# A graph network's last pass takes each message's target number as a float out of the message load

### What does this kernel compute?

```python
h = jnp.maximum(_layernorm(x, axis=-1), 0.0)
edge_feat = jnp.concatenate([h[row], h[col]], axis=-1)
g = jax.nn.gelu(edge_feat @ mlp_w1 + mlp_b1, approximate=False)
edge_weight = jax.nn.sigmoid(g @ mlp_w2 + mlp_b2)[:, 0]
# loops of weight 1 are appended to row, col and edge_weight: row_f, col_f, ew_f
deg = jax.ops.segment_sum(ew_f, col_f, num_segments=n)
dinv = jnp.where(deg > 0, jax.lax.rsqrt(deg), 0.0)
norm = dinv[row_f] * ew_f * dinv[col_f]
msg = (h @ conv_w)[row_f] * norm[:, None]
out = x + jax.ops.segment_sum(msg, col_f, num_segments=n) + conv_b
```

### Which lines change?

The row by target is laid out anew: 64 words for the edge network come first, one is left unused, three small numbers stand at words 65 to 67, the target number last of them, and the 128 words of the message follow; the row keeps its 196 words. The target pass loads 129 words for each edge, the target number and the message, instead of 128. POOL and ACT take the target number as a float from that load, so ACT's copy of the numbers (`dest`), its signal and its buffer go. POOL and ACT now wait for the message load where they waited for the copy, and the distances no longer wait for POOL's matrices of three groups before. In the send pass ACT and DVE each write their part of a row with two copies instead of one, since the three numbers lie between. The weights pass reads as many words as before, from other places in the row.

```diff
@@ -24,8 +24,7 @@
 
 SRC_1, SRC_HI, DST_LO, DST, DROW = 65, 66, 67, 68, 69
 META = 5
-T_META = 4
-T_DST = 2
+T_META, T_DST, T_X = 65, 67, 68
 
 
 class Plan:
@@ -70,7 +69,8 @@
     c.LAST = nb - 1
     c.AGW = AGW = 2 * d
     c.ZW = ZW = d + 1
-    c.TW = TW = T_META + hid + d
+    assert hid < T_META
+    c.TW = TW = T_X + d
 
 
     c.rows_s = nc.dram_tensor("rows_by_source", [pl.dump[0] + G * P, attr], f32).ap()
@@ -1376,10 +1376,11 @@
                         q = at.slot(4)
 
                         wait(act, sent[q], at.uses(4, 0, -1) * (16 * G))
-                        a.activation(msg[:, q, :, 0:T_META - 1], c.meta[:, at.tiles(), :], ACT.Copy)
+                        a.activation(msg[:, q, :, T_META:T_X], c.meta[:, at.tiles(), :], ACT.Copy)
                         a.activation(want[:, q, :], c.where[:, at.tiles()], ACT.Copy)
                         act.wait_ge(x_ready, at.g(1))
-                        a.activation(msg[:, q, HALF:G, T_META:TW], ps_x[at.slot(2)][:, HALF:G, 0:W], ACT.Copy).then_inc(high_ready, 1)
+                        a.activation(msg[:, q, HALF:G, 0:hid], ps_x[at.slot(2)][:, HALF:G, 0:hid], ACT.Copy)
+                        a.activation(msg[:, q, HALF:G, T_X:TW], ps_x[at.slot(2)][:, HALF:G, hid:W], ACT.Copy).then_inc(high_ready, 1)
 
                 act.wait_ge(cleared, 1)
                 run_groups(act, groups, 2, body)
@@ -1398,9 +1399,10 @@
                         dve.wait_ge(x_ready, at.g(1))
 
                         wait(dve, sent[q], at.uses(4, 0, -1) * (16 * G))
-                        v.tensor_copy(msg[:, q, 0:HALF, T_META:TW], ps_x[at.slot(2)][:, 0:HALF, 0:W]).then_inc(low_ready, 1)
-
-                v.memset(msg[:, :, :, 0:T_META], 0.0).then_inc(cleared, 1)
+                        v.tensor_copy(msg[:, q, 0:HALF, 0:hid], ps_x[at.slot(2)][:, 0:HALF, 0:hid])
+                        v.tensor_copy(msg[:, q, 0:HALF, T_X:TW], ps_x[at.slot(2)][:, 0:HALF, hid:W]).then_inc(low_ready, 1)
+
+                v.memset(msg[:, :, :, hid:T_X], 0.0).then_inc(cleared, 1)
                 run_groups(dve, groups, 3, body)
 
             @block.tensor
@@ -1461,7 +1463,7 @@
     assert UNIT[1] == G
     UNROLL, BATCH, ROWS, LOW = 16, 4, 8, 2
     TAIL = (groups - 1) // BATCH * BATCH + 2 * BATCH - groups
-    RW = T_META + hid
+    RW = T_X
     with Scope(nc, "weights") as s:
         row = s.sb("row", [P, ROWS, G, RW])
         hot = s.sb("hot", [P, UNROLL, G, P], bf16)
@@ -1526,7 +1528,7 @@
                 def body(at):
                     if at.has(3):
                         act.wait_ge(row_in[at.slot(ROWS, 3)], at.uses(ROWS, 3) * 16)
-                        a.activation(c.tmeta[:, at.tiles(3), :], row[:, at.slot(ROWS, 3), :, 0:3], ACT.Copy).then_inc(fields_ready, 1)
+                        a.activation(c.tmeta[:, at.tiles(3), :], row[:, at.slot(ROWS, 3), :, T_META:T_X], ACT.Copy).then_inc(fields_ready, 1)
                     if at.has(1):
                         t = at.slot(2, 1)
                         act.wait_ge(p_ready, at.g(2))
@@ -1628,7 +1630,7 @@
                     pe.wait_ge(hot_t_ready, at.g(ahead + 1))
 
                     wait(pe, gelu_ready, at.g(ahead + 1 - 2))
-                    t_.matmul(ps_p[t], c.ident[:, :], row[:, at.slot(ROWS, ahead), :, T_META:RW], start=True, stop=False)
+                    t_.matmul(ps_p[t], c.ident[:, :], row[:, at.slot(ROWS, ahead), :, 0:hid], start=True, stop=False)
                     for j in range(G):
                         for k in range(3):
                             last = t_.matmul(ps_p[t][:, j, :], hot_t[:, t, j * P:(j + 1) * P],
@@ -1734,12 +1736,11 @@
     LOW = 2
     assert UNIT[1] == G
     with Scope(nc, "target") as s:
-        msg = s.sb("msg", [P, 4, G, d])
+        msg = s.sb("msg", [P, 4, G, TW - T_DST])
         line = s.sb("line", [P, 4, G * P], bf16)
         hot_t = s.sb("hot_t", [P, 2, G * P], bf16)
         hot = s.sb("hot", [P, 4, G, P])
         apart = s.sb("apart", [P, 2, G - LOW, P])
-        dest = s.sb("dest", [P, 4, G])
         same = s.sb("same", [P, 2, G, nb], bf16)
         chosen = s.sb("chosen", [P, 2, G, nb])
         factor = s.sb("factor", [P, 2, G])
@@ -1748,9 +1749,9 @@
         ps_sum = [s.bank(f"ps_sum{u}") for u in range(2)]
         msg_in = [s.sem(f"msg_in{q}") for q in range(4)]
         line_in = [s.sem(f"line_in{q}") for q in range(4)]
-        (dest_ready, apart_ready, pool_step, hot_t_ready, u_ready, low_ready, high_ready, same_ready, chosen_ready, factor_ready,
+        (apart_ready, pool_step, hot_t_ready, u_ready, low_ready, high_ready, same_ready, chosen_ready, factor_ready,
          weight_ready, sums_ready, added) = s.sems(
-            "dest_ready apart_ready pool_step hot_t_ready u_ready low_ready high_ready same_ready chosen_ready factor_ready "
+            "apart_ready pool_step hot_t_ready u_ready low_ready high_ready same_ready chosen_ready factor_ready "
             "weight_ready sums_ready added")
         lines = c.src_rows.rearrange("(g r) e -> g (r e)", r=G)
 
@@ -1767,7 +1768,7 @@
                         q = at.slot(4)
 
                         wait(sp, sums_ready, at.g(1 - 4))
-                        sp.dma_start(msg[:, q, :, :], target_rows(c.rows_d[0:pl.rows[1], :], at, T_META + hid, TW)).then_inc(msg_in[q], 16)
+                        sp.dma_start(msg[:, q, :, :], target_rows(c.rows_d[0:pl.rows[1], :], at, T_DST, TW)).then_inc(msg_in[q], 16)
 
                 run_groups(sp, groups, 4, body)
 
@@ -1777,13 +1778,13 @@
 
                 def body(at):
                     q = at.slot(4)
-                    pool.wait_ge(dest_ready, at.g(1))
+                    pool.wait_ge(msg_in[q], at.uses(4) * 16)
                     pool.wait_ge(weight_ready, at.g(1))
 
                     wait(pool, sums_ready, at.g(1 - 4))
                     pool.sem_inc(pool_step, 1)
                     for j in range(LOW):
-                        last = g_.tensor_scalar(hot[:, q, j, :], c.iota[:, :], dest[:, q, j:j + 1], weight[:, q, 0, j:j + 1],
+                        last = g_.tensor_scalar(hot[:, q, j, :], c.iota[:, :], msg[:, q, j, 0:1], weight[:, q, 0, j:j + 1],
                                                 ALU.is_equal, ALU.mult)
                     last.then_inc(low_ready, 1)
 
@@ -1795,14 +1796,12 @@
 
                 def distances(at, ahead):
                     q = at.slot(4, ahead)
-
-                    wait(act, low_ready, at.g(ahead + 1 - 4))
+                    act.wait_ge(msg_in[q], at.uses(4, ahead) * 16)
+
                     wait(act, high_ready, at.g(ahead + 1 - 2))
-                    a.activation(dest[:, q, :], c.tmeta[:, at.tiles(ahead), T_DST], ACT.Copy).then_inc(dest_ready, 1)
-                    act.wait_ge(dest_ready, at.g(ahead + 1))
                     for j in range(LOW, G):
                         last = a.activation(apart[:, at.slot(2, ahead), j - LOW, :], c.iota[:, :], ACT.Abs,
-                                            bias=dest[:, q, j:j + 1], scale=-1.0)
+                                            bias=msg[:, q, j, 0:1], scale=-1.0)
                     last.then_inc(apart_ready, 1)
 
                 def body(at):
@@ -1917,7 +1916,7 @@
 
                         wait(pe, added, at.g(2 - 2))
                         for j in range(G):
-                            last = t_.matmul(ps_sum[t][:, 0:d], hot[:, q, j, :], msg[:, q, j, :], start=(j == 0), stop=(j == G - 1))
+                            last = t_.matmul(ps_sum[t][:, 0:d], hot[:, q, j, :], msg[:, q, j, 1:1 + d], start=(j == 0), stop=(j == G - 1))
                         last.then_inc(sums_ready, 1)
 
                 run_groups(pe, groups, 5, body)
```

### What does the profiler show before the change?

The page is one execution under the profiler, slowest core; times in us unless marked ns, Lnnn a source line. Parts: engine busy times, 40 slices in busy tenths (PEclk is TensorE's granted clock), DMA queues, the critical chain, the costliest instruction groups (busy, mean ns, idle before and its releaser), DMA issues. The chain is left out here.

```text
span 8670.7 us, 194488 instructions
## 1 busy us (share of the span) xinstructions
PE 4983.3 (57%) x44832; PEld 4148.8 (48%) x44833; DVE 5234.4 (60%) x18608; ACT 3812.9 (44%) x11245; POOL 6235.7 (72%) x6844
## 2 busy tenths in 40 slices
PE   0222222222388888888874544445554488878887
PEld 0111111111277777777763444444444466657776
DVE  6666666666677777777766222222222377778888
ACT  3000000000277777777762222222222355558887
POOL 0777777777377777777762777777777766669998
PEclk9999999999999999999996555555555588889999
DMA  4222222222153333333350222222222233338887
GB/s 154 56 57 56 57 56 57 56 57 56 43 172 81 81 81 81 81 81 81 81 76 20 79 80 79 79 80 79 80 79 79 81 72 71 73 70 209 207 207 196
DMA packets 904036, 762.90 MB, mean 88 GB/s; under 512 B 352948, under 2 KB 810867, under 8 KB 903988
## 3 DMA queue, kind: packets, MB, share of 16 engines
q1 hardware_dynamic: 692698, 392.17, 18.2%
q0 software_dynamic: 188224, 341.43, 13.5%
q10 hardware_dynamic: 23066, 28.74, 1.0%
HBM read 479.93 MB, written 281.95 MB: 88 GB/s over the span
## 5 line engine op out<-in xcount | busy, mean ns | idle before, releaser
L1357 POOL DMA_INDIRECT rows_by_target<-send_msg,send_want x1708 | 1640.2, 960 | 666.3 <-issue 519.1
L1022 POOL DMA_INDIRECT layer_bt<-table_b,layer_row x1708 | 1619.1, 948 | 649.8 <-issue 514.0
L592 POOL DMA_INDIRECT rows_by_source<-sort_edge,sort_row_i x1612 | 1563.6, 970 | 686.9 <-issue 479.1
L1421 PE MATMUL send_ps_x<-lut_x,send_hot_t 128*128 x5124 | 896.5, 364 | 1065.0 <-ACT send_msg L1382 1051.6
L1421 PEld LDWEIGHTS send_ps_x<-lut_x,send_hot_t 128*128 128x128 bf16 x5124 | 685.9, 139 | 1230.1 <-issue 1176.7
L1401 DVE COPY send_msg<-send_ps_x 128x384 f32<-128x384 f32 x427 | 238.0, 557 | 1598.9 <-DMA rows_by_target<-send_msg,send_want 1598.9
L553 PE MATMUL sort_pre<-sort_hot,earlier_b 128*128 128x392 bf16 x403 | 204.2, 507 | 1536.2 <-DVE sort_hot L491 1536.2
L1203 PE MATMUL layer_ps_ag<-lut,layer_hot_t 128*128 x5124 | 871.1, 277 | 312.4 <-DVE layer_prod L1113 305.6
L573 ACT ACTIVATE sort_edge<-sort_lo 128x12 f32 (+1 forms) x403 | 87.5, 217 | 1919.0 <-DMA sort_edge<-edge_attr 1873.5
L1786 POOL TENSOR_SCALAR target_hot<-iota,target_dest,target_weight 128x128 f32<-128x128 f32 x902 | 784.1, 877 | 104.1 <-DVE target_weight L1874 97.2
L553 PEld LDWEIGHTS sort_pre<-sort_hot,earlier_b 128*128 128x128 bf16 x403 | 41.9, 104 | 1621.3 <-DVE sort_hot L491 830.8
(11 more groups left out here) (237 smaller groups left out, 13401.0 us busy)
## 6 DMA issues: line engine op xcount, KB each, us to landing
target_msg<-rows_by_target SPq DMA_DIRECT2D x451, 256.0 KB, 3.8
weights_row<-rows_by_target SPq DMA_DIRECT2D x451, 136.0 KB, 2.6
layer_row<-rows_by_source SPq DMA_DIRECT2D x427, 140.0 KB
target_line<-sources_by_target SPq DMA_DIRECT2D x451, 128.0 KB, 3.4
sort_edge<-edge_attr SPq DMA_DIRECT2D x402, 140.0 KB, 2.4
layer_bt<-table_b,layer_row POOLq DMA_INDIRECT x1708
rows_by_target<-send_msg,send_want POOLq DMA_INDIRECT x1708, 2.4
rows_by_source<-sort_edge,sort_row_i POOLq DMA_INDIRECT x1612, 2.3
```

The source lines that it names most:

```text
L592: nc.gpsimd.indirect_dma_start(c.rows_s[:, :], bass.IndirectOffsetOnAxis(row_i[:, q, 0, j:j + 1], 0), edge[:, q, j, :], None).then_inc(edg ...
L1022: nc.gpsimd.indirect_dma_start(bt[:, q, j, :], None, c.tab_b[0:pl.n, :], bass.IndirectOffsetOnAxis(row_i[:, q, j, DST:DST + 1], 0)).then_i ...
L1357: nc.gpsimd.indirect_dma_start(c.rows_d[:, :], bass.IndirectOffsetOnAxis(want[:, q, j:j + 1], 0), msg[:, q, j, :], None).then_inc(sent[q], 16)
L1421: last = t_.matmul(ps_x[t][:, j, 0:W], hot_t[:, t, j * P:(j + 1) * P], c.lut_x[:, bass.ds(blocks[j // UNIT[0]] * (3 * W) + k * W, W)], sta ...
```

### What were the times without the change?

| what | value |
|---|---|
| time, median of 3 | 8676.89 us (8665.29 to 8678.0) |
| profiled execution: its own time, and the span of its trace | 8672.47 us, 8670.7 us |
| busy over the span: POOL, DVE, PE, ACT | 72%, 60%, 57%, 44% |
| target pass, steady part 7800 to 8600 us: POOL, ACT, DVE, PE busy | 733, 708, 664, 646 of 800 us |
| the same part: share of the DMA engines, granted TensorE clock | 0.82, 1.00 |
| ACT copies of target numbers (L1801), whole pass | 438 recorded, 90.3 us |
| POOL matrices of the target pass (L1786), whole pass | 902, 784.1 us, mean 877 ns |
| POOL scatters of the send pass (L1357), 427 groups: busy, idle before them | 1640.2 us, 666.3 us |

### What happened to the run time?

The kernel now needs 1.5% more time.

The changed kernel takes 8800.61 us (median; 8790.3 to 8802.79) against 8672.69 us for the kernel before (median of four executions): 1.0148 times, 95% interval 1.0136 to 1.0161, or 128 us more.

What follows compares the result with a forecast made beforehand. VectorE was taken to set the old pace, 1.90 us a group, and a loop around the message load the new one, 2.26; 451 groups losing 0.36 us each make 162 us, so 8838 us, between 8765 and 8915.

Steps and rivals of the forecast that it cites:

- The copy alone buys nothing: Target pass: taking the 0.24 us copy from ACT buys about nothing, since VectorE sets the pace of 1.90 us a group.
- The loop of three groups: Target pass: waiting for message h+4 makes three groups take 6.78 us, 2.26 a group, against 5.70; 162 us lost.
- A slower load or a lower TensorE clock: Target pass: loads of 516 bytes or a lower TensorE clock could stretch the loop further; no size given.
- The send pass: Send pass: the extra copies stand beside POOL's scatters, 5.4 us a group with idle time; put at nothing.
- The way to the other side, 8605 us: Target pass: early messages and VectorE held by ACT let groups fall to POOL's 1.74 us; faster had 0.06.

### Why was the prediction right, and where its size was off?

The main cause: in the changed kernel ACT waits for the message of the next group ahead of the matrices of the group at hand. A message buffer comes free with the sums of group h and holds message h+4; since the matrices of h+3 stand behind that message's distances, the sums of h, a load, and the sums of h+3 form a loop, and three groups can't take less than that loop. In the trace of the changed kernel one turn is 1.33 (sums to issue) + 3.20 (landing) + 0.60 + 0.86 (distances, matrices) + 0.33 (signal) = 6.32 us, where three groups took 5.70 us before. In the mean of 326 groups it is 6.45 us, and in 309 of them the sums began within 0.36 us of the end of ACT's matrices. It is shown from both sides. The kernel before with this one wait added took 8869.5 us against 8684.35 us; the changed kernel with the two steps of ACT's program in the other order, so that the loop has four groups, took 8708.85 us; and with ACT's copy and its old waits put back it took 8692.37 us. A wait for the message given to POOL alone, in the kernel before, made 8692.8 us: POOL waits for its own group's message, so its loop has four groups. Needing the message ahead of the sums is thus not the cause as such; the place of ACT's wait, ahead of older work, is.

**The copy alone buys nothing: right.** The prediction held that VectorE sets the pace of 1.90 us a group, so that taking 0.24 us from ACT gives nothing. In the kernel before, the sums began within 0.24 us of the end of POOL's matrices in every group, and POOL stopped once in four groups for VectorE's weights (7850 to 8550 us: who waited for whom, us in total, times, longest):

```profile
POOL target_hot L1786 <- DVE target_weight L1874: 52.9, 92, 0.6
```

With the order of ACT's two steps swapped and no copy, a group took 1.93 us in the mean, and late messages still held ACT for 106 of 700 us. But its turns that nothing held up can be read by themselves: from VectorE's weights to those four groups later no turn took less than 7.60 us, and 47 of 90 lie between 7.60 and 7.62, as all 92 turns of the kernel before do. So 1.90 us a group is the floor without the copy as well as with it.

**The loop of three groups: right, its landing put too long.** It was forecast at 6.78 us, 2.26 a group; measured were 2.15 a group, 6.45 us for three. The mis-sized term is the landing. I put in the median of the kernel before, 3.8 us; the changed kernel shows a median of 3.2 (2.8 to 5.3), and in the mean 3.35 us pass from issue to ACT's distances. That is 0.45 us too much in three groups, or 0.45 / 3 x 451 = 68 us. The other way went the time from the sums to the issue, 1.37 where 1.32 was put in, and the signal from ACT's matrices to TensorE, 0.27 where 0.20 was put in: 0.12 us, or 18 us. Together that is a loop 0.33 us shorter than forecast, or 50 us; the target pass lost 118 us where 162 were forecast, 44 less. Why the landing shrank is argued and not shown: with longer groups fewer message loads are under way at a time (by estimate 3.2 / 2.15 = 1.5 against 3.8 / 1.90 = 2.0), and the share of the DMA engines fell from 0.82 to 0.72, but no run changed the load on the queue by itself.

By the Trainium skill, "DMA: Bandwidth & Descriptors", section "Latency and other measured facts", a lighter load on the DRAM gives a smaller fixed cost of a transfer. The traces agree in direction: the median landing of the message loads was 3.8 us at a DMA share of 0.82 and 3.2 at 0.72, and 3.9 again at 0.85 with the copy back, where groups took 1.90 us. That it is the DRAM, and not the queue, no run here shows.

**A slower load or a lower TensorE clock: no.** With the copy back and 129 words still loaded, a group took 1.90 us, as before; the landing of 3.9 us against 3.8 cost nothing there. The granted clock of the steady part was 0.97 against 1.00 (the full 2.4 GHz), and the mean of the sums' matmuls 294 ns against 287 ns over the pass. The clock goes with the waits and not with the load: 1.00 with the copy back and the longer load, 0.94 with ACT's wait alone and the old load. Its price is small: eight matmuls of 7 ns more are 0.06 us in the loop of 6.45 us.

**The send pass: right.** It was put at nothing. Everything ahead of the weights pass came 1.9 us later in the changed trace, where runs with the same send pass differ by 14 us. POOL's scatters there took 1638.6 us with 669.0 us of idle time before them, against 1640.2 and 666.3.

**The weights pass: missed.** I put in nothing for it, without a reason of its own. Its loads took 867.2, 868.2 and 869.0 us in the three kernels with the new layout and 859.0, 858.7 and 860.2 us in the three with the old one, and the changed kernel with the copy back, which has the layout but not the loop, was 8 us slower than the kernel before. So about 8 of the 128 us go with the new layout. Why is open: the load takes the first 68 words of a row in both layouts, and only what the engines read out of its buffer lies elsewhere; the loads landed in 2.6 us in the median in all six kernels, and no run took the layout apart.

**The way to the other side, 8605 us: did not come.** It needed messages that land early and a VectorE that only ACT held to its pace. The second was not so, by the floor of 7.60 us for four groups without the copy. The messages landed 0.6 us earlier than I had put in, and some 0.75 us more would have been needed to bring three groups from 2.15 back to 1.90 us each (3 x 0.25).

The Trainium skill, "Perfetto Trace Analysis", section "Optimization Strategy", says that the same gap, repeating on the engine that should be saturated, can mean too few buffers. The gap was there: ACT waited for a message 315 times in the 326 groups of the steady part. But with the same four buffers the swapped order took back 104 of the 128 us (128 less the 24 that were left), so here moving the wait in the program was enough for most of it; whether more buffers would have done the same was not tried.

### What carries over to other kernels?

When an engine starts to wait for a load, follow its program order: every older piece of work behind that wait is delayed as well, and a buffer ring of four then closes after three groups. Add up the loop (release to issue, landing, the work up to the next release, signals) and divide by the groups that it spans; if that exceeds the present pace, the load sets the pace, however little each engine is busy. Put the wait behind the older work, or ask for the data later, before counting what a removed instruction saves.

### What did the runs show of the hardware that I had not expected?

The landing time is not a constant of the load: the same message loads, 256 to 258 KB, landed in 3.8 to 3.9 us in the median when a group took 1.90 to 1.93 us and in 3.2 us when it took 2.15 or 2.30 us, so the loop through the queue cost less here than the old landing said. Pieces of 516 bytes instead of 512 took no time that showed: 1.90 us a group with either.
